# Cross-attention: the masks of eight of twelve score slots written into PSUM by ScalarE, the context's split and a pair of transposes moved

**Trace summary.** The page is one execution under the profiler, slowest core; times in us unless marked ns, Lnnn a source line. Parts: engine busy times, 40 slices in busy tenths (PEclk is TensorE's granted clock), DMA queues, the critical chain, the costliest instruction groups (busy, mean ns, idle before and its releaser), DMA issues.

```text
span 1353.6 us, 34511 instructions
## 1 busy us (share of the span) xinstructions
PE 1254.5 (93%) x11122; PEld 1146.9 (85%) x11122; DVE 897.3 (66%) x2932; ACT 653.3 (48%) x1524; POOL 510.7 (38%) x709
## 2 busy tenths in 40 slices
PE   4899999999998779999999999999999987999994
PEld 4788989889887678999999999999999876888883
DVE  3785674765855457777777777777777676655545
ACT  3443344333333226565565565565565653555530
POOL 2332241331432343244444444444444451333336
PEclk9999999999999889999999999999999998999997
DMA  8499700000000335555555555555555353333359
GB/s 201 108 232 233 164 0 0 0 0 0 0 0 22 77 97 126 148 147 134 136 138 143 144 143 134 137 136 145 143 143 147 74 139 82 99 107 98 105 136 252
DMA packets 131262, 151.39 MB, mean 112 GB/s; under 512 B 41107, under 2 KB 111108, under 8 KB 131156
## 3 DMA queue, kind: packets, MB, share of 16 engines
q1 hardware_dynamic: 124436, 134.55, 40.9%
q0 software_dynamic: 6160, 15.69, 3.5%
q10 hardware_dynamic: 576, 0.07, 0.0%
HBM read 79.27 MB, written 45.82 MB: 92 GB/s over the span
## 4 chain that ended last, share of the span: by engine, by line
PE 51%; DMA 3%; DVE 3%; POOL 2%; issue 1%; SPq 1%; ACT 1%; POOLq 0%; DVEq 0%; ACTq 0%
PE psum L874 9%; PE psum L1123 7%; PE psum L1157 6%; PE psum L1143 6%; PE psum L1292 5%; PE psum L1138 5%; PE psum L1312 3%; PE psum L1092 2%; PE psum L1185 2%; PE psum L1204 1%; PE psum L1171 1%; DMA e_hi<-routed_y 1%; DMA e_lo<-routed_y 1%; PE psum L1283 1%; PE psum L1300 1%
## 5 line engine op out<-in xcount | busy, mean ns | idle before, releaser
L2179 DVE CUSTOM_DVE_ANT_0 junk<-psum,biasq 112x375 f32<-112x375 f32 x512 | 269.8, 543 | 113.1 <-issue 96.7
L1649 ACT ACTIVATE pr<-psum 125x448 f32<-125x448 f32 x384 | 205.3, 545 | 72.6 <-PE psum L1143 64.5
L1143 PE MATMUL psum<-qst,kst 97*125 97x224 f32 x768 | 224.5, 353 | 0.0
L1123 PE MATMUL psum<-kst,qst 96*112 96x376 f32 x512 | 166.4, 351 | 2.8 <-DVE smax L2179 2.7
L1143 PEld LDWEIGHTS psum<-qst,kst 97*125 97x125 f32 x768 | 145.9, 190 | 6.6
L1138 PE MATMUL psum<-flagk,negbig 125*125 125x448 bf16 x384 | 138.9, 362 | 3.6 <-ACT pr L1649 3.2
L716 POOL TENSOR_TENSOR rs<-rs,neg_half 112x1 f32<-112x1 f32 x32 | 18.2, 569 | 268.2 <-DVE rs L2092 268.2
L840 POOL DMA_INDIRECT routed_y<-yb,yrow x61 | 58.7, 962 | 123.4 <-ACT yb L1826 120.8
L1123 PEld LDWEIGHTS psum<-kst,qst 96*112 96x112 f32 x512 | 89.4, 180 | 11.1 <-DVE smax L2179 5.4
L1157 PE MATMUL psum<-pr,vaug 125*32 125x112 f32 x3072 | 94.4, 264 | 0.0
L1157 PEld LDWEIGHTS psum<-pr,vaug 125*32 125x32 f32 x3072 | 70.9, 110 | 15.8 <-issue 6.1
(11 more groups left out here) (319 smaller groups left out, 3518.1 us busy)
## 6 DMA issues: line engine op xcount, KB each, us to landing
kst<-khi SPq DMA_DIRECT2D x64, 376.0 KB, 4.4
routed_h<-in_route_pad SPq DMA_DIRECT2D x6, 3640.0 KB
kst<-klo SPq DMA_DIRECT2D x32, 376.0 KB, 6.1
ctxT<-in_ctxT SPq DMA_DIRECT2D x32, 375.0 KB, 3.5
hblk<-routed_h SPq DMA_DIRECT2D x61, 130.0 KB, 2.1
qst<-qhi SPq DMA_DIRECT2D x128, 56.0 KB, 2.4
stage<-in_e SPq DMA_DIRECT2D x21, 256.0 KB, 3.5
maskq<-in_mask SPq DMA_DIRECT2D x32, 164.1 KB
```

The lines of the kernel that those rows point to most:

```text
L1123: pe.matmul(bank[max_bank(n, par, hd)][0:T, 0:S2E], head(qst[par][0:ROWS], hd), pair(kst[par][0:ROWS], hd // 2), start=True, stop=True).th ...
L1143: mm = pe.matmul(bank[q % 2][0:KP, cols(i, 2 * T)], pair(kst[par], n)[:, cols(q // HPB, KP)], both(qst[par], n), start=False, stop=True, s ...
L1649: nc.scalar.activation(pr[q % PROBS][:].rearrange("k i q -> k (i q)"), bank[q % 2][0:KP, 0:GT], ACT.Exp, scale=1.0 / HD ** 0.5).then_inc(s ...
L2179: nc.vector.tensor_tensor_reduce(out=junk[:, hd % 2, :], in0=bank[max_bank(n, par, hd)][0:T, 0:S2], in1=biasq[:, par, :], scale=1.0, scala ...
```

**Old kernel.**

| what | value |
|---|---|
| time, median of 3 runs (lowest to highest) | 1354.52 us (1353.05 to 1355.61) |
| the profiled execution: its time, its span | 1355.61 us, 1353.6 us |
| busy share of the span: TensorE (PE), its weight loads, VectorE (DVE), ScalarE (ACT), GpSimd | 93%, 85%, 66%, 48%, 38% |
| the chain that ended last: PE, DMA, DVE, ACT | 51%, 3%, 3%, 1% |
| mask matmuls (L1138): 384, mean, first and last start | 362 ns, 501.1 us, 1083.9 us |
| exponentials (L1649): 384, mean, busy, idle before them | 545 ns, 205.3 us, 72.6 us |
| context's high part in the middle of the stage (L1547): 27, mean | 821 ns |
| context's low part (L1943), one at 816.65 us | 0.94 us |

**Reference program.**

```python
def _L0_xattn_ref(query, key, value, mask, wq, wk, wv, w_out):
    N_HEADS = 16
    D_MODEL = 256
    HEAD_D = D_MODEL // N_HEADS
    ...
    Q = split(jnp.einsum('bsd,ed->bse', query, wq))
    K = split(jnp.einsum('bsd,ed->bse', key, wk))
    V = split(jnp.einsum('bsd,ed->bse', value, wv))
    scores = jnp.einsum('bhqd,bhkd->bhqk', Q, K) / np.sqrt(hd)
    scores = jnp.where(mask[:, None, :, :] == 1, jnp.float32(-1000000000.0), scores)
    attn = jax.nn.softmax(scores, axis=-1)
    out = jnp.einsum('bhqk,bhkd->bhqd', attn, V)
    out = out.transpose(0, 2, 1, 3).reshape(B, Sq, D)
    return jnp.einsum('bsd,ed->bse', out, w_out)
...
x = x + _L0_xattn_ref(_layernorm(x, axis=-1), ctx_1024, ctx_1024, mask_BxSxS2_ik1, ...)
```

**Modification.** Three things. In slots 2 to 9 of each row TensorE no longer writes the mask: ScalarE does, with a copy of the flags scaled by the negative constant straight into the PSUM bank, after the exponentials of slot q-2 have left it, and TensorE's scores wait for that copy. Slots 0, 1, 10 and 11 keep the matmul. The split of a row's context into high and low parts moves from the end of the third step before its attention (slot 9 on ScalarE, the end of the step on VectorE) to the head of the step that follows, ahead of the exponentials of slot 0 on ScalarE and behind the first two maxima on VectorE. The transposes of h, which the Q projection needs, move from the end of slot 4 to slot 5, ahead of the weighted values, and ScalarE's copy of their result moves behind the exponentials of slot 5.

```diff
--- before.py
+++ after.py
@@ -84,6 +84,7 @@
 DENSE = (3, 7)
 HPB = 4
 FIRST_MAXIMA = 2
+WRITTEN = range(2, 10)
 MAXIMA = ((0, 0, 0, 0), (1, 1, 1, 0), (1, 1, 0, 1), (0, 1, 0, 0), (1, 0, 0, 0), (1, 1, 1, 0), (1, 0, 0, 1), (0, 1, 0, 0))
 LN_EPS, RMS_EPS = 1e-5, 1e-6
 
@@ -1133,6 +1134,9 @@
                 if q == 0:
                     pe.wait_ge(s2["negm_in"], 16 * (b + 1))
                     pe.wait_ge(s2["flags"], b + 1)
+                if q in WRITTEN:
+                    pe.wait_ge(s["cmask"], G * len(LEVELS) + len(WRITTEN) * b + q - WRITTEN[0] + 1)
+                    return
                 pe.wait_ge(s2["exp"], SLOTS * b + q + 2)
                 flags = flagk[:, par, q // HPB, :].unsqueeze(1).broadcast_to([KP, HPB, T])
                 pe.matmul(bank[q % 2][0:KP, 0:GT], negbig[:], flags, start=True, stop=False, skip_group_check=True)
@@ -1230,6 +1234,8 @@
                         score(t, par, q, i)
                         if maxima:
                             row_max(*nxt, heads_at(q, i))
+                    if q == 5 and following >= 2:
+                        transpose_h(*far)
                     if q % HPB == 1 and q > HPB:
                         for earlier in range(q - HPB - 1, q - 1):
                             weighted_values(t, par, earlier)
@@ -1244,8 +1250,6 @@
                         project_k(*far, q - 1)
                     if q == 3 and not first:
                         transpose_o(*prev)
-                    if q == 4 and following >= 2:
-                        transpose_h(*far)
                     if q == 5 and following >= 2:
                         project_q(*far)
                     if q == 5 and not first:
@@ -1648,6 +1652,15 @@
                 act.wait_ge(s2["pv_done"], done + 1)
                 nc.scalar.activation(pr[q % PROBS][:].rearrange("k i q -> k (i q)"), bank[q % 2][0:KP, 0:GT], ACT.Exp, scale=1.0 / HD ** 0.5).then_inc(s2["exp"], 1)
 
+            def write_mask(t, par, q):
+
+                b = t * RB + par
+                if q == WRITTEN[0]:
+                    act.wait_ge(s2["flags"], b + 1)
+                act.wait_ge(s2["exp"], SLOTS * b + q + 2)
+                flags = flagk[:, par, q // HPB, :].unsqueeze(1).broadcast_to([KP, HPB, T])
+                nc.scalar.activation(bank[q % 2][0:KP, 0:GT].rearrange("k (i q) -> k i q", i=HPB), flags, ACT.Copy, scale=-BIG).then_inc(s["cmask"], 1)
+
             def copy_pv(t, par):
                 p = t * RB + par
                 act.wait_ge(s2["pv_done"], SLOTS * (p + 1) + PROBS)
@@ -1680,23 +1693,25 @@
                 act.wait_ge(s[f"stage{n % STAGES}"], 16 * (n // STAGES + 1))
                 nc.scalar.copy(weight_tile(0, k), stage[:, n % STAGES]).then_inc(s["w_hi"], 1)
 
-            def step(t, par, first=False, following=2, context=True):
+            def step(t, par, first=False, following=2):
                 early = t * RB + par if isinstance(t, int) else RB
                 prev, nxt, far = ahead(t, par, -1), ahead(t, par, 1), ahead(t, par, 2)
                 for q in range(SLOTS):
+                    if q == 0 and following >= 2 and not first:
+                        high_context(*far)
                     if q == 0 and early >= 2:
                         keep_h(*ahead(t, par, -2))
                     if q == 9 and following >= 2:
                         copy_v(*far, 1)
-                    if q == 9 and context:
-                        high_context(*ahead(t, par, 3))
                     exponentials(t, par, q)
+                    if q == 5 and following >= 2:
+                        copy_h(*far)
+                    if q + 2 in WRITTEN:
+                        write_mask(t, par, q + 2)
                     if q == 1 and not first:
                         copy_pv(*prev)
                     if q in (1, 2) and following >= 2:
                         high_k(*far, q - 1)
-                    if q == 4 and following >= 2:
-                        copy_h(*far)
                     if q == 5 and following >= 2:
                         high_q(*far)
                     if q == 5 and not first:
@@ -1745,11 +1760,11 @@
                 for par in range(RB):
                     step(t, par)
             for par in range(RB):
-                step(ROUNDS, par, context=ROUNDS * RB + par + 3 < B)
-            step(ROUNDS + 1, 0, following=1, context=False)
+                step(ROUNDS, par)
+            step(ROUNDS + 1, 0, following=1)
             high_shared(0)
             high_shared(1)
-            step(ROUNDS + 1, 1, following=0, context=False)
+            step(ROUNDS + 1, 1, following=0)
 
             def silu(g, m):
                 act.wait_ge(s["g_ps"], shared_at(g) + m + 1)
@@ -2199,6 +2214,8 @@
                 between = {(4, 3): sigmoid_sum, (5, 0): sigmoid, (5, 1): two_largest, (5, 2): their_experts, (6, 0): weight_sum, (6, 3): over_sum}
                 if following >= 1:
                     maxima(*nxt, range(FIRST_MAXIMA))
+                if following >= 2 and not first:
+                    low_context(*far)
                 for q in range(SLOTS):
                     for place in range(4):
                         if place == 3:
@@ -2240,7 +2257,6 @@
                     slot_numbers(*placed)
                 if norm:
                     scale_row(*coming)
-                    low_context(*coming)
 
             def last_mlp(m):
                 hidden1(G - 1, m, alone=True)
```

**Estimate beforehand.** TensorE was taken to bound the stage (busy 522 of 523 us): 1.5 us a row from eight masks, less 0.8 to 0.9 us of waits, leaves 0.6 us, 19 us over 32 rows, so 1336 us (range 1318 to 1355).

**Outcome.** Change in run time: -1.6%.

The changed kernel takes 1333.43 us (1329.61 to 1334.84) against 1353.78 us of the kernel before, measured beside it: a ratio of 0.9842, with a 95% interval of 0.9826 to 0.9858. It is 1.6% faster. The profiled execution has a span of 1331.9 us, 21.7 us shorter than that of before.

The account below looks back on a forecast made before the run.

Parts of the forecast that it names:

- the sum: Per row, 1.5 us gained less 0.8 to 0.9 us lost leaves 0.6 us; over 32 rows 19 us, giving 1336 us.
- The main cause: On TensorE, each removed mask matmul frees 0.19 us; eight free 1.5 us a row, at most 48 us over 32 rows.
- The moves: Context's 0.82 us and transposes of h only move, freeing the row's end; K projection in slot 1 still finds its low part.
- The stall in slot 5: Slot 5's scores wait for slot 3's exponentials, then the mask copy; TensorE, with about 0.8 us of work left, stalls 0.5 us.
- The Q projection waiting another 0.3 us for h: ScalarE copies h behind two more exponentials and one more mask, so the Q projection on TensorE waits another 0.3 us.
- Multiplying by 32 rows: The 0.6 us that a row stays ahead, taken for all 32 rows of the stage, makes 19 us.
- The load on ScalarE: Eight mask copies of about 0.55 us add 4.4 us a row; ScalarE goes from 60% to about 90% busy mid-stage.
- The rival: ScalarE's order limits slots 2 to 9, each row losing over 1.5 us: about 1364 us; slower by over 0.2% had chance 0.14.

**Why the prediction was right, and where its sizes were off.**

The forecast was 1336 us (1318 to 1355), faster; measured were 1333.43 us against 1353.78. The direction and the time came out, and the cause was the one forecast. That the time came within 3 us is in part luck: a row of the middle gained 0.98 us where 0.6 were forecast, which over 32 rows would be 31 us in place of 19, and the first and the last row, which the sum did not treat apart, took much of that back.

- **The main cause, as forecast: 0.19 us of TensorE for each mask that leaves it.** Each of the 32 rows is worked in twelve slots, and eight of its twelve mask matmuls went to ScalarE. TensorE bounded the stage (busy 522 of 523 us). The stretches of a row in which it did not wait for ScalarE shrank by 0.36 us for two masks and by 0.15 to 0.19 us for one. With ScalarE writing these masks, and the context's split and the transposes of h left where they were, the kernel took 1331.49 us and a row 17.48 us. With only the context's split and the transposes moved it took 1354.03 us and a row 18.45 us, against 1352.61 and 18.48 us before. So the masks are the whole gain.
- **The moves, forecast to be harmless.** Right in the total, and the runs say more: the later place of the transposes costs 0.20 us a row (they no longer fill a wait in slot 4), and the context's earlier work at the next row's head gives 0.19 us back (the exponentials of slot 9 no longer stand behind it). With ScalarE's masks the row takes 17.48 us either way.
- **The stall in slot 5, forecast at 0.5 us.** The mechanism was right: high part of K, exponentials of slot 3, mask copy, scores, one after another. It measured 0.33 us. With the mask of slot 5 alone given back to TensorE the row fell from 17.48 to 17.36 us.
- **The Q projection waiting another 0.3 us for h.** This step failed: no such wait appeared. From the row maximum ahead of it to the Q projection pass 0.26 us in both kernels. The weighted values, 0.9 us of TensorE, stand between the transposes and the projection and cover ScalarE's queue. All in all a middle row lost 0.5 us of its 1.5, where 0.8 to 0.9 were forecast, and gained 0.98 us: 27.5 us over 28 intervals. Of the 0.5 us, 0.33 us are the stall in slot 5; some 0.14 us more lie in the same slots and are not traced to a wait.
- **Multiplying by 32 rows.** This step failed, and to the other side. It took every row for a middle row. Beside its scores the last row has neither row maxima nor K, Q and V projections, and the first row lacks the K projection and most of what belongs to the row before. Exponentials and mask copy, 1.04 us a slot in sequence on ScalarE, are then longer than TensorE's own work in several slots. The first row's interval took 25.7 us in place of 22.3, and the last row's stretch 34.7 us in place of 29.9. With the masks of these two rows alone given back to TensorE they took 22.1 and 29.6 us, and the kernel 1326.38 us.
- **The load on ScalarE, forecast at about 90%.** It came to 82% (395.8 of 485 us). The forecast's own terms make less than 90%: 60% of an 18.3 us row and 4.4 us of copies are 15.3 us, or 86% of a row of 17.7 us. The copy was sized right, at 0.55 us, but neighbours on ScalarE overlap: the next instruction starts 0.49 us after the copy.
- **The rival.** That ScalarE would become the limit of every row did not happen in the middle. In the last row it did, in slots 0 to 5: they took 6.5 us in place of 5.0, with ScalarE busy 6.32 us and TensorE 4.96 us. ScalarE had been busy without a gap in these slots before (5.00 of 5.00 us), so there was no room beside that work for the copies.

What stays open: the last row's slots account for 4.2 us of the 4.9 us lost at the end. Most of the rest is a wait of TensorE of 0.90 us, ahead of the last row, for the transfer of the negated maxima. It appeared as well with the moves left out (0.67 us), and not with slot 5's mask by matmul in all rows, where ScalarE wrote the last row's other masks as before. So it does not hang on the last row's masks; what brings it was not found.

**What to carry to other kernels.**

Where one engine is busy all the time, moving a small instruction to one with room gives back its start-to-start distance (0.19 us here), not its listed duration (0.36 us), and only where the other engine's answer is in time: look for the slots with the least work of the bound engine and leave the instruction there in place. Treat the first and the last pass of a software pipeline apart, since work that hides in the middle is exposed at the ends; here, with the masks of two rows of 32 back on the first engine, the kernel was 7 us faster still (1326.38 against 1333.43 us). A change that comes in three parts should be run by parts: two of the three here were worth nothing together.

**What the runs showed of the hardware.**

In the last row of the changed kernel three waits of TensorE of 0.37 to 0.56 us, in slots 3 to 5, were followed by a granted clock of 0.50 for 9.9 us, in which the engine was busy 9.49 us. With the masks of that row written by TensorE, and the waits gone, the same row ran at 1.00. Slots 0 to 5 took 1.5 us more with the waits, and those behind them, at the lower clock, 2.6 us more. A longer wait, of 0.90 us for a transfer, stood ahead of the row in the changed kernel. It is not needed for the fall: with slot 5's mask alone written by TensorE that wait was absent, and the clock stood at 0.54 over the 3.7 us behind waits of 0.36, 0.53, 0.56 and 0.37 us.

In the first row the granted clock was 0.67 over its slots up to the maxima's transpose, and these took 17.3 us. With all of the first row's masks by TensorE it was 0.84 and 13.8 us in the kernel before, 0.82 and 14.0 us with only these masks put back, and 0.78 and 15.5 us with the moves alone.

The Trainium skill, "TensorE: Matmul & The Clock Gate", section "A second HAM failure mode: psum-queue depth-cycling", tells of a kernel in which frequent small idles between groups of matmuls make the clock go up and down. The last row agrees with it: with slot 5's mask by TensorE no wait in the row was over 0.56 us before the clock fell. In the middle rows, one wait of 0.33 us a row left the clock at 1.00.
